# Attention and quantised feed-forward on one core: probability-value products in pairs of steps, and one masked maximum per diagonal bank

## What was changed

- `times_v` is called on even steps only, for the two steps before; until now on every step for the step before.
- A diagonal bank has one masked maximum per head over its whole length, with a bf16 mask of 512 columns (zeros, and the triangle in the last 128). Until now it had a plain maximum over the columns ahead of the triangle, and a masked one over the triangle.
- The bank counts per step come from a table (`BANK_CUTS`), no longer from a rule with estimated room.
- Jobs, the steps of output stores, fetches, reciprocals, joins, normalisation and row maxima are placed anew. `load_max` stands ahead of the other DMA work of its step, and the spreading of the reciprocals has a step of its own behind them.

```diff
-LEADS = [14, 12, 12, 14]
-FIRST_LEAD = 10
...
+BANK_CUTS = [
+    [0, 3, 6, 9, 11, 15, 19, 22, 24, 26, 32, 35, NMB],
+    [0, 4, 9, 13, 14, 17, 22, 22, 24, 28, 32, 37, NMB],
+    [0, 5, 9, 11, 12, 15, 19, 22, 23, 27, 31, 36, NMB],
+    [0, 3, 5, 8, 10, 13, 16, 20, 23, 27, 31, 36, NMB],
+]
...
-XT_STEPS = 6, 7, 9, 11
-KV_STEPS = 13, 15
-VT_STEP = 21
-Q_STEPS = 17, 19, 36, 40
-WO_STEPS = 23, 26, 29, 33
+XT_STEPS = 7, 9, 11, 12
+KV_STEPS = 15, 17
+VT_STEP = 24
+Q_STEPS = 19, 22, 33, 37
+WO_STEPS = 13, 14, 21, 25
...
-O_STEPS = 5, 13, 17, 25, 29, 37, 41, 49
-FETCH_STEPS = 27, 34, 42, 49
-RECIP_STEPS = 30, 37, 45, 52
-JOIN_STEPS = 33, 40, 48, 55
+O_STEPS = 6, 14, 18, 26, 30, 38, 42, 50
+FETCH_STEPS = 23, 31, 44, 53
+RECIP_STEPS = 26, 34, 47, 56
+SPREAD_STEPS = [s + 1 for s in RECIP_STEPS]
+JOIN_STEPS = 29, 37, 50, 59
...
-def banks_at(n, first=False):
...
+def banks_at(n):
+
+    w, i = divmod(n + UNIT_STEPS - MAX_STEP, UNIT_STEPS)
+    begin, end = (NMB * (w + 1) + c for c in BANK_CUTS[w - 1][i:i + 2])
...
@@ SyncE, batch
+                    if n % UNIT_STEPS == MAX_STEP + 2:
+                        if n // UNIT_STEPS < UNITS - 1:
+                            load_max(n // UNIT_STEPS + 1, b)
+                        elif not last:
+                            load_max(0, b + 1)
                     if at := due(O_STEPS, n, b, last):
                         store_o(*at)
                     if at := due(FETCH_STEPS, n, b, last):
                         fetch(*at)
-                    if at := due(RECIP_STEPS, n, b, last):
+                    if at := due(SPREAD_STEPS, n, b, last):
                         spread_inverse(*at)
-                    if n % UNIT_STEPS == MAX_STEP + 2 and n // UNIT_STEPS < UNITS - 1:
-                        load_max(n // UNIT_STEPS + 1, b)
...
-                        if n == 3 * UNIT_STEPS + MAX_STEP + 2:
-                            load_max(0, b + 1)
@@ TensorE, batch
                         if slot == PV_SLOT:
-                            if n:
+                            if n and n % 2 == 0:
+                                times_v(b, par, n - 2)
                                 times_v(b, par, n - 1)
-                            elif not first:
+                            elif n == 0 and not first:
+                                times_v(b - 1, 1 - par, STEPS - 2)
                                 times_v(b - 1, 1 - par, STEPS - 1)
@@ VectorE, bank
-                free_keys = length - P if diag else length
-                if free_keys:
-                    last = dve.tensor_reduce(table[:, :, 1 if diag else 0:(1 if diag else 0) + 1], view[:, :, 0:free_keys],
-                                             AX.X, ALU.max)
                 if diag:
...
                     for m in range(n):
-                        last = dve.tensor_tensor_reduce(masked[:, i % 2, m], view[:, m, free_keys:length], causal[:, :], 1.0, NEG,
-                                                        ALU.add, ALU.max, table[:, m, 2:3])
+                        last = dve.tensor_tensor_reduce(masked[:, i % 2, m * length:(m + 1) * length], view[:, m, :],
+                                                        causal[:, CHUNK - length:CHUNK], 1.0, NEG, ALU.add, ALU.max,
+                                                        table[:, m, 1:2])
+                else:
+                    last = dve.tensor_reduce(table[:, :, 0:1], view, AX.X, ALU.max)
```

More of the change, by code:

```diff
@@ L117, with left_over @@
     put(_s, "q", _i, 1)
-SUMSQ_STEP = 0
+SUMSQ_STEPS = 2, 2, 3, 3
 RMS_STEP = 4
-SCALE_STEPS = [5, 6, 9, 11]
-PART_STEPS = [15, 17, 19, 21, 38, 42]
-O_STEPS = 5, 13, 17, 25, 29, 37, 41, 49
-FETCH_STEPS = 27, 34, 42, 49
-RECIP_STEPS = 30, 37, 45, 52
-JOIN_STEPS = 33, 40, 48, 55
+SCALE_STEPS = [6, 7, 9, 10]
+PART_STEPS = [17, 19, 22, 24, 38, 42]
+O_STEPS = 6, 14, 18, 26, 30, 38, 42, 50
[3 more added lines that the diff above has]
+JOIN_STEPS = 29, 37, 50, 59
+def left_over(steps, i):
+    return steps[i] >= STEPS
 def due(steps, n, b, last):
@@ L145 @@
 BUILT, INITS = 3, 2
-LN_STEP = 35
-NORM_STEP = 38
-AMAX_STEP = 42
+LN_STEP = 28
+NORM_STEPS = 30, 32, 33, 37
+AMAX_STEPS = 33, 35, 44, 46
 LAST_MAX = max(JOBS)
@@ L151 @@
 NJOB = {"xT": 4, "kv": 2, "q": 4, "vT": 1, "max": UNITS, "wo": 4}
-def banks_at(n, first=False):
[L156 to L172, removed]
+def banks_at(n):
+    w, i = divmod(n + UNIT_STEPS - MAX_STEP, UNIT_STEPS)
+    begin, end = (NMB * (w + 1) + c for c in BANK_CUTS[w - 1][i:i + 2])
     cuts = [begin + ((end - begin) * i + 1) // SLOTS for i in range(SLOTS + 1)]
     return [range(cuts[i], cuts[i + 1]) for i in range(SLOTS)]
+FIRST_BANKS = NMB + BANK_CUTS[-1][UNIT_STEPS - MAX_STEP]
 def jobs_of(b, first, last):
@@ L219, in attention_ffn @@
         ident_bf = sb("ident_bf", [P, P], BF16)
-        causal = sb("causal", [P, P])
+        causal = sb("causal", [P, CHUNK], BF16)
         minus_half = sb("minus_half", [P, TILES])
@@ L236, in attention_ffn @@
         vst = [sb(f"vst{p}", [P, TILES, NKV, VW]) for p in range(2)]
-        maxes = sb("maxes", [P, NKV * TILES, 3])
+        maxes = sb("maxes", [P, NKV * TILES, 2])
         minus_max = sb("minus_max", [P, NKV * TILES])
@@ L241, in attention_ffn @@
         max_rows = sb("max_rows", [3 * NKV * TILES, P], BF16)
-        masked = sb("masked", [P, 2, NKV, P], BF16)
+        masked = sb("masked", [P, 2, CHUNK], BF16)
         prob = sb("prob", [P, PROBS, NKV, CHUNK])
@@ L502, in batch @@
                             store_parts(1, b + 1)
-                        if n == 2 * UNIT_STEPS:
+                        if n == PART_STEPS[3] + 3:
                             sp.wait_ge(scores, (b * STEPS + 2 * UNIT_STEPS) * NKV)
@@ L507, in batch @@
                             store_parts(2, b + 1)
-                        if n == 3 * UNIT_STEPS + MAX_STEP + 2:
-                            load_max(0, b + 1)
             every_batch(sp, batch)
+            if left_over(SPREAD_STEPS, 2):
+                spread_inverse(NB - 1, 2)
             store_o(NB - 1, 7)
@@ L640, in _ @@
             pe.wait_ge(inited, INITS)
-            for i in range(NMB + FIRST_LEAD):
+            for i in range(FIRST_BANKS):
                 bank(0, 0, i)
@@ L657, in batch @@
                         if slot == PV_SLOT:
-                            if n:
+                            if n and n % 2 == 0:
+                                times_v(b, par, n - 2)
                                 times_v(b, par, n - 1)
-                            elif not first:
+                            elif n == 0 and not first:
+                                times_v(b - 1, 1 - par, STEPS - 2)
                                 times_v(b - 1, 1 - par, STEPS - 1)
-                        for i in banks_at(n, first)[slot]:
+                        for i in banks_at(n)[slot]:
                             if i < UNITS * NMB:
@@ L672, in _ @@
             every_batch(pe, batch)
+            times_v(NB - 1, 1, STEPS - 2)
             times_v(NB - 1, 1, STEPS - 1)
@@ L833, in batch @@
                             job(kind, i, of, par ^ other)
-                        if not last and head in (SIDE_HEAD, 3) and 0 <= n - SUMSQ_STEP < 4:
-                            sumsq_pair(n - SUMSQ_STEP, b + 1, head == 3)
+                        if not last and head == 3:
+                            for i in range(4):
+                                if SUMSQ_STEPS[i] == n:
+                                    sumsq_pair(i, b + 1, False)
+                                    sumsq_pair(i, b + 1, True)
                         if not last and head == SIDE_HEAD and n - 1 in PART_STEPS:
@@ L839, in batch @@
                             first_part(PART_STEPS.index(n), b + 1)
-                        if not first and head in (SIDE_HEAD, 3) and 0 <= n - NORM_STEP < 4:
-                            normalise(b - 1, 2 * (n - NORM_STEP) + (head == 3))
+                        if not first and head in (SIDE_HEAD, 3) and n in NORM_STEPS:
+                            normalise(b - 1, 2 * NORM_STEPS.index(n) + (head == 3))
             every_batch(act, batch)
@@ L941, in bank @@
                 table = maxes[:, :, :].rearrange("p (j t) s -> p j t s", j=NKV)[:, heads[0]:heads[0] + n, qt]
-                free_keys = length - P if diag else length
-                if free_keys:
-                    last = dve.tensor_reduce(table[:, :, 1 if diag else 0:(1 if diag else 0) + 1], view[:, :, 0:free_keys],
-                                             AX.X, ALU.max)
                 if diag:
-                    if i >= 2 or not (isinstance(b, int) and b == 0):
-                        wait_apart(dve, bank_read, b * UNITS * NMB + i - 1)
+                    if i >= 2 or b:
+                        dve.wait_ge(bank_read, b * UNITS * NMB + i - 1)
                     for m in range(n):
-                        last = dve.tensor_tensor_reduce(masked[:, i % 2, m], view[:, m, free_keys:length], causal[:, :], 1.0, NEG,
```

(14 more changed lines are left out.)

3 lines of the change are left out of this document (removed).

## The computation

```python
def attn(x, w_q, w_k, w_v, w_o, norm_w):            # x: (8, 1024, 256), 16 heads of 16, 4 key/value heads
    xn = x * rsqrt(mean(x * x, -1) + eps) * norm_w
    q, k, v = heads(xn @ w_q), heads(xn @ w_k), heads(xn @ w_v)
    q, k = q * rf, k * rf                           # a table by position
    scores = einsum('brknd,bkmd->brknm', q5, k) / 4
    p = softmax(where(causal, scores, -inf), -1)
    return x + (p @ v) @ w_o
x = layernorm(x + attn(x, ...))
# int8 feed-forward: one scale for the whole x, int8 weights, then * scales + bias
x = layernorm(x + ffn(x, weight_int8, weight_scale, bias))
```

## Baseline

| | before |
|---|---|
| median of three runs | 1418.24 us |
| the profiled execution: its own time, its span | 1411.03 us, 1409.3 us |
| busy share: TensorE, VectorE, ScalarE, GpSimd | 84%, 73%, 64%, 32% |
| busy in 560 to 720 us: TensorE, VectorE, ScalarE | 145.21, 121.34, 107.72 of 160 us |
| chain that ended last: TensorE, VectorE, DMA, issue, ScalarE | 53%, 13%, 9%, 9%, 8% |
| masked maximum of 128 columns (1024 of them), and reading its result | 282 ns, 83 ns |
| maximum of 384, of 256 columns | 552 ns, 418 ns |
| exponential, mean of all forms | 496 ns |
| TensorE's waits for VectorE ahead of bank products of 512, 384, 256, 128 columns | 11.3, 3.4, 4.0, 1.6 us |

### One profiled run, no edit

The page is one execution under the profiler, slowest core; times in us unless marked ns, Lnnn a source line. Parts: engine busy times, 40 slices in busy tenths (PEclk is TensorE's granted clock), DMA queues, the critical chain, the costliest instruction groups (busy, mean ns, idle before and its releaser), DMA issues.

```text
span 1409.3 us, 22712 instructions
## 1 busy us (share of the span) xinstructions
PE 1178.1 (84%) x7076; PEld 460.2 (33%) x7076; DVE 1023.8 (73%) x3733; ACT 904.3 (64%) x2106; POOL 457.8 (32%) x660
## 2 busy tenths in 40 slices
PE   4599788998799898998899879989899879974553
PEld 2123232333233322333234323333234323322442
DVE  6687676787777877786778768777678678822696
ACT  4067656764687576765676568757676557572695
POOL 2023233332244133323333234413332322132574
PEclk9579979998999999998899999999899899997665
DMA  3634814161233415251506133431425141010023
GB/s 110 129 54 110 207 44 92 40 115 35 73 59 73 85 54 85 51 99 33 99 29 112 41 79 61 82 68 54 86 50 100 34 92 38 25 48 31 30 90 119
DMA packets 71128, 102.79 MB, mean 73 GB/s; under 512 B 19169, under 2 KB 36321, under 8 KB 71009
## 3 DMA queue, kind: packets, MB, share of 16 engines
q1 hardware_dynamic: 71008, 101.35, 32.2%
HBM read 59.11 MB, written 41.42 MB: 71 GB/s over the span
## 4 chain that ended last, share of the span: by engine, by line
PE 53%; DVE 13%; DMA 9%; issue 9%; ACT 8%; POOL 4%; SPq 3%; ACTq 0%; POOLq 0%; DVEq 0%
PE ps_o L622 16%; PE ps_t L604 15%; PE ps_m L590 13%; DVE maxes L944 5%; ACT prob L780 4%; PE ps_j L566 3%; DMA qst<-max_rows 3%; DVE masked L950 3%; PE ps_j L551 3%; PE ps_j L546 2%; SPq L434 2%; DVE prob L1068 1%; ACT o_sb L789 1%; DMA inv_scr<-denom_inv 1%; DMA denom<-o_scr 1%
## 5 line engine op out<-in xcount | busy, mean ns | idle before, releaser
L780 ACT ACTIVATE prob<-ps_t 128x512 f32<-128x512 f32 (+3 forms) x1536 | 686.9, 496 | 388.9 <-PE ps_t L604 382.0
L944 DVE TENSOR_REDUCE maxes<-ps_m 128x1 f32<-128x512 f32 (+3 forms) x1152 | 628.4, 566 | 207.5 <-PE ps_m L590 200.7
L604 PE MATMUL ps_t<-qst,kst 99*128 99x512 bf16 (+3 forms) x1536 | 502.2, 346 | 86.4 <-DMA qst<-max_rows 70.7
L590 PE MATMUL ps_m<-kst,qst 96*128 96x512 bf16 (+3 forms) x1536 | 472.3, 350 | 40.9 <-DMA qst<-scratch 17.2
L1182 POOL TENSOR_SCALAR_AFFINE_SELECT prob<-prob 128x512 f32<-128x512 f32 x256 | 162.5, 635 | 614.6 <-ACT prob L780 614.3
L622 PE MATMUL ps_o<-prob,vst 128*32 128x512 f32 (+3 forms) x3072 | 340.3, 516 | 8.3 <-ACT o_sb L789 7.1
L950 DVE CUSTOM_DVE_ANT_0 masked<-ps_m,causal 128x128 bf16<-128x128 f32 x1024 | 266.3, 282 | 26.9 <-PE ps_m L590 23.6
L604 PEld LDWEIGHTS ps_t<-qst,kst 99*128 99x128 bf16 x1536 | 151.8, 100 | 339.6 <-ACT prob L780 183.8
L590 PEld LDWEIGHTS ps_m<-kst,qst 96*128 96x128 bf16 x1536 | 145.6, 101 | 317.9 <-DVE maxes L950 107.8
L622 PEld LDWEIGHTS ps_o<-prob,vst 128*32 128x32 f32 x3072 | 62.9, 110 | 130.3 <-issue 76.9
L950 DVE DVE_READ_ACCUMULATOR2_ANT maxes<- 128x1 f32 x1024 | 84.7, 83 | 0.1
(11 more groups left out here) (108 smaller groups left out, 769.9 us busy)
## 6 DMA issues: line engine op xcount, KB each, us to landing
qst<-scratch SPq DMA_DIRECT2D x90, 256.0 KB, 8.4
o_scr<-o_sb SPq DMA_DIRECT2D x64, 256.0 KB, 3.7
scratch<-parts SPq DMA_DIRECT2D x15, 768.0 KB, 3.3
rows<-in_L_attn_x_dram SPq DMA_DIRECT2D x8, 1024.0 KB, 8.5
sT<-o_scr SPq DMA_DIRECT2D x32, 256.0 KB
spread<-inv_scr SPq DMA_DIRECT2D x32, 256.0 KB
out_dram<-prob SPq DMA_DIRECT2D x8, 1024.0 KB, 4.4
kst<-scratch SPq DMA_DIRECT2D x48, 128.0 KB, 4.1
```

What stands on the lines that cost most here:

```text
L590: last = pe.matmul(ps_m[:, g, n * length:(n + 1) * length], qst[u // 2][0:KROWS, NKV * (u % 2) + j, qt * P:(qt + 1) * P], kst[par][0:KROWS ...
L604: pe.matmul(ps_t[:, i % RING, q0:CHUNK], kst[par][:, head, kt * P:(kt + 1) * P], qst[u // 2][:, NKV * (u % 2) + head, c * CHUNK + q0:(c + ...
L780: act.activation(prob[:, n % PROBS, head, q0:CHUNK], ps_t[:, i % RING, q0:CHUNK], ACT.Exp, scale=DH ** -0.5).then_inc(exped, 1)
L944: last = dve.tensor_reduce(table[:, :, 1 if diag else 0:(1 if diag else 0) + 1], view[:, :, 0:free_keys], AX.X, ALU.max)
```

## On the chip

Slower: a run takes 4.9% more time than it did.

| | before | after |
|---|---|---|
| median time | 1418.03 us | 1485.89 us (1478.84 to 1488.69, four runs) |
| ratio of after to before, 95% interval | | 1.0486 [1.0431, 1.0541] |
| the profiled execution: its own time, its span | 1411.03, 1409.3 us | 1487.82, 1486.1 us |
| TensorE busy, and idle (span less busy) | 1178.1, 231.2 us | 1182.1, 304.0 us |
| VectorE, ScalarE busy | 1023.8, 904.3 us | 975.9, 886.8 us |

What follows compares the result with a forecast made beforehand. The prediction took TensorE to set the pace in the attention batches. Its terms summed as 1418 - 35 - 28 - 10 + 5 = 1350 us; it predicted 1348 us, range 1308 to 1392 us.

Steps and rivals of the forecast that it cites:

- The term for what the new placement adds: After a doubled burst ScalarE must catch up while TensorE issues eight scores without a break: 5 us taken back.
- The wait for the maximum rows: TensorE at batch boundaries: loading the rows earlier removes most of one large wait per batch, about 35 us over seven boundaries.
- The pairs: TensorE's value products, two steps back to back: one entry and exit of 0.15 us saved in 192 pairs, about 28 us.
- strongest way to be slower: Doubled burst starves ScalarE; score ring blocks TensorE 0.5 us in each of 192 pairs: 1440 us; chance of slower 0.06.
- The one masked maximum per diagonal bank: VectorE loses 20 reductions per unit, some 10% of its work; TensorE's bank-product waits, about 20 us, halve: 10 us won.
- TensorE sets the pace of the batches: Attention batches: TensorE busy 144 to 146 us of every 160 us, VectorE 121 to 124, ScalarE about 109.

Runs made afterwards that it cites:

- the best placement: Changed kernel with third spreading at step 47, projections and splits on old steps, first two fetches, reciprocals, spreadings and joins later: 1353.67 us with pairs, 1322.77 us with single steps.
- the fastest version that computes the whole reference: Changed kernel with third spreading at step 47, projections and splits on old steps, first two joins later, value products one step at a time: 1322.77 us, ratio 0.933.

## Looking back

### Why the prediction was wrong

**The main cause.** The change was slower because it put two pieces of DMA work in bad places around query loads of 1.5 MB, and each makes TensorE wait about 7 us once per batch. First, the third spreading of the reciprocals is due at step 48 in a batch of steps 0 to 47, so it runs at step 0 of the next batch, behind that batch's query load; its 16 KB write took 11.4 us until the next transfer could follow, against 1.41 us before, GpSimd waited for it in program order ahead of a mask, and TensorE waited 55.9 us for the mask. With this spreading one step earlier, and nothing else, the changed kernel took 1420.8 instead of 1485.9 us. Second, the projections and splits that feed the other query load moved, and with them the load, from step 24 to 27, while it is needed at step 32 as before; TensorE waited 49.7 us. With seven eighths of that load left out the changed kernel took 1427.0 us. With both edits it took 1355.3 us, 4.2% under the kernel before. Nothing has to be left out for it: with the spreading one step earlier and the projections and splits on their old steps, so that the load goes out at step 24, it took 1368.7 us (ratio 0.9696 [0.9644, 0.9748]). The Trainium skill says of this ("DMA: Bandwidth & Descriptors", section "Queues, rings and completion order") that on each DMA engine descriptors are consumed in ring order; by that rule a small write issued behind a large load from the same queue starts behind it, and the 11.4 us against 1.41 us agree.

The waits taken out were 105.6 us (55.9 + 49.7), and 130.6 us were won. The two traces divide it: TensorE's idle time fell from 304.0 to 203.4 us, about the two waits, and its busy time from 1182.1 to 1153.6 us for the same products. The clock has a part in the second: after TensorE had idled 7.86 us in one of these waits, its granted clock was 0.50 from 576.15 to 579.60 us, the level of 1.2 GHz, and 1.00 from 579.95 on; the score products of 512 columns took 0.63 and then 0.38 us. Its mean granted clock was 0.888 of 2.4 GHz in the changed kernel and 0.925 with both waits out. How much of the 28.5 us of busy time is the clock was not separated.

```profile
577.14 0.63 PE L600 MATMUL ps_t<-qst,kst 99*128 99x512 bf16 x1
...
580.12 0.38 PE L600 MATMUL ps_t<-qst,kst 99*128 99x512 bf16 x1
```

**The step that failed.** The term for what the new placement adds stood at 5 us, and covered only ScalarE catching up after a burst; the two new waits measured 105.6 us, and taking them out won 130.6 us. The forecast took the profile's waits of the kernel before and asked which of them the change removes. It had seen that the spreading moves behind the load of the maximum rows with two steps between, and counted that as gain alone; it did not ask what else those steps put ahead of the spreading, nor what the moved jobs did to the other query load. The table of steps held it: a step number of 48 in a batch of 48 steps, and a load whose source moved by three steps while its use did not.

**The wait for the maximum rows, priced at 35 us.** The wait itself was read rightly: it fell from 70.7 to 39.9 us in the changed kernel, and at the boundary from 5.07 to 0.15 us. But a wait that goes is not time won. In the kernel before, the load of the maximum rows put first and the spreading one step later, with nothing else changed, brought the wait down by 38 us and the time by 5 us (1408.8 us, ratio 0.9966 [0.9933, 0.9999]). TensorE's wait for the masked maxima rose by as much, from 9.9 to 48.7 us: the query load now left later, an output store stood close behind it and was readable 14.4 us after its issue, where it was 6.7 us, and VectorE, which waited for the sums in it, emptied no bank meanwhile.

**The pairs (value products of two steps back to back), priced at 28 us won.** This had the wrong sign. The saving in the burst is there: 1.86 us for two steps against 2.00 us. The Trainium skill says ("TensorEngine Tiling (Array Packing)", section "Key Properties" of "Tiling Modes") that a change of tiling mode drains TensorE, and fewer changes would save that; the 0.14 us agree in sign. But the kernel before with the pairs alone was 10 us slower (1423.7 us), and in the best placement the pairs cost 31 us (1353.7 against 1322.8 us). The reading is this: in a burst of 1.86 us TensorE fills neither ring, and each holds only three tiles; after it the two readers, ScalarE at about 0.6 us per full tile and VectorE at 0.68 us, have to catch up. The runs show that the loss hangs on both readers: in the placement where the pairs cost 31 us, with half the exponentials' columns left out they still lost 14 us (1317.1 against 1303.1), and with half the maxima's columns left out as well they won 24.6 us (1245.9 against 1270.5). That it goes through the two rings alone is not shown: half the maxima's columns also frees VectorE for its other work, and that cut by itself was not run. The forecast had the starved ScalarE as its strongest way to be slower, and gave it only one of the two rings and a 6% chance. Why the pairs cost 31 us in one placement and 10 us in another (1368.7 against 1358.9 us, with intervals that overlap) stays open. The waits that the profile names for the two rings do not tell them apart: 48.1 against 16.0 us in the first, 46.0 against 16.9 us in the second. Nor does the idle time, 22 and 24 us more with pairs. The difference stands in TensorE's busy time, 13 us longer with pairs in the first and 7 us shorter in the second. Busy time is no pure work here: a product of 512 columns is shown as 0.38 us long while the next can start after 0.22 us, so waits of up to 0.16 us count as busy.

**The one masked maximum per diagonal bank, in place of two maxima, priced at 10 us won.** Right in kind and near in size: with it alone the kernel before took 1407.4 us against 1415.3 us, ratio 0.9953 [0.9915, 0.999]. The working was rougher than the result. VectorE lost 4% of its busy time (1023.8 to 983.9 us), not the 10% stated, since the masked maxima grew longer. And of the 20 us of waits that were to halve, one wait of 9.8 us was of another kind and stayed; the short waits for the masked maxima fell from 9.9 to 4.0 us.

**What held.** TensorE sets the pace of the batches: in the fastest version that computes the whole reference (1322.8 us) it is busy 755.6 of the 800 us from 240 to 1040 us, VectorE 628.6. But it does not set it alone: with half the exponentials' columns left out, leaving out half the maxima's columns as well took about another 70 us with pairs (1317.1 to 1245.9 us) and 30 us without (1303.1 to 1270.5 us). The sum of 1350 us looks confirmed by the 1355.3 us with both waits out, but that is partly luck: one of its terms, the pairs, has the other sign, and another, the wait for the maximum rows, was worth 5 us by itself where 35 us were counted. Against the trace of the kernel before, the version with both waits out has 24.5 us less TensorE busy time (1153.6 us) and 27.8 us less idle time (203.4 us).

### What to carry to other kernels

When a change moves many steps in one table, follow each transfer from its issue to its use before and after, ask what large transfer stands ahead of it in the same queue, and look for steps that wrap into the next round. A wait removed at one point is worth only what the next wait behind it leaves: try the reordering alone before counting it. Grouping TensorE's work in longer bursts pays only when the buffers cover the burst for every engine that reads behind it; with three tiles for each reader it cost 10 to 31 us here.

### What the runs showed of the hardware

- A write of 16 KB issued 3.4 us behind a load of 1.5 MB on the same queue took 11.4 us until its follower could start, and 1.41 us with the queue free. A store of 256 KB issued 4.3 us behind such a load was readable after 14.4 us, and after 6.7 us when it was issued 9.1 us behind it.
- VectorE's masked maximum over a PSUM tile costs hardly more than the plain maximum of the same size: 682 ns for 512 columns against 685 ns, 553 ns for 384 and 417 ns for 256, where plain ones took 552 and 418 ns.

```profile
L952 DVE TENSOR_REDUCE maxes<-ps_m 128x1 f32<-128x512 f32 x512 | 330.8, 685 | 196.5 <-PE ps_m L586 196.3
L948 DVE CUSTOM_DVE_ANT_0 masked<-ps_m,causal 128x512 bf16<-128x512 f32 x256 | 165.3, 682 | 46.5 <-PE ps_m L586 46.0
```

These are groups by form of the changed kernel. The extra instruction that reads the result (83 ns, 1024 times) overlaps in part: in the kernel before one starts 0.20 us after a masked maximum of 0.28 us.

- After 7.86 us without a product TensorE's granted clock was 0.50 (1.2 GHz) for 3.45 us in which it was busy throughout, then 1.00; products of 512 columns took 0.63 and 0.38 us.
